# The small experts' gate and up product once for two large experts, with 416 columns, behind a down projection

### What does this kernel compute?

```python
x = x + _L0_xattn_ref(_layernorm(x, axis=-1), ctx_2048, mask_BxS2_bk0)
x = x + _L0_attn_ref(_layernorm(x, axis=-1), w_q, w_k, w_v, w_o)
x = x + _L0_ffn_ref(_layernorm(x, axis=-1), gate_w, Wg, Wu, Wd, cWg, cWu, cWd)

HIDDEN, NUM_EXPERTS, TOP_K, MOE_INTER, GROUP, NUM_CHUNK, CHUNK_INTER, SMALL_SCALE = 512, 32, 4, 192, 2, 16, 128, 0.05
def _moe(x2d, Wg, Wu, Wd, cw):
    g = jnp.einsum('th,ehi->eti', x2d, Wg)
    u = jnp.einsum('th,ehi->eti', x2d, Wu)
    a = jax.nn.silu(g) * u * cw.T[:, :, None]
    return jnp.einsum('eti,eih->th', a, Wd)
w, sel = _routing(x, gate_w)                                                     # the best 4 of 32
cw_large = jnp.zeros((T, NUM_EXPERTS), x.dtype).at[rows, sel].add(w)
cw_small = jnp.zeros((T, NUM_CHUNK), x.dtype).at[rows, sel // GROUP].add(w)      # a chunk for two experts
large = _moe(x, Wg, Wu, Wd, cw_large)
small = _moe(x, cWg, cWu, cWd, cw_small)
return (large + SMALL_SCALE * small).reshape(B, S, H)
```

### What was edited?

The gathered rows of both experts of a pair now lie side by side in one tile, so that the chunk's gate and up products are made once for a pair, with 416 columns. They are made in the pair's first step, behind the down projection of the expert before; the large expert's 36 matmuls stay where they were. The chunk's activation gets a tile (`aTc`), semaphores and functions of its own on ACT and DVE, and those stand at the end of the pair's first step, behind `y_out`. The chunk uses the PSUM banks `pair[:, 1]` and `vl`. The number of down projections and their matmuls stay.

```diff
@@ -222,18 +222,22 @@
         dn = [[sb(f"dn_{part}{n}", [P, 2, D], F32R) for part in ("hi", "lo")] for n in range(2)]
         cgu = [[sb(f"cgu_{part}{n}", [P, 2, NC, CI], F32R) for part in ("hi", "lo")] for n in range(2)]
         cdn = [[sb(f"cdn_{part}{n}", [P, D], F32R) for part in ("hi", "lo")] for n in range(2)]
-        xT = [[sb(f"xT_{part}{n}", [P, NC, CAP], F32R) for part in ("hi", "lo")] for n in range(2)]
-        aT = [[sb(f"aT_{part}{n}", [P, 3, 2 * P], F32R) for part in ("hi", "lo")] for n in range(2)]
+        xT = [sb(f"xT_{part}", [P, NC, 2, CAP], F32R) for part in ("hi", "lo")]
+        aT = [[sb(f"aT_{part}{n}", [P, 2, 2 * P], F32R) for part in ("hi", "lo")] for n in range(2)]
+        aTc = [[sb(f"aTc_{part}{n}", [P, 2, 2 * P], F32R) for part in ("hi", "lo")] for n in range(2)]
         xg = [ctx_sb[:, n, 0:2, :] for n in range(2)]
         y_sb = [ctx_sb[:, n, 2:4, :] for n in range(2)]
-        act_g = sp_sb[:, :, :].rearrange("p h k -> p (h k)")[:, 0:3 * CAP].rearrange("p (k n) -> p k n", k=3)
...
+        act_a = probs_buf[:, H * S:H * S + 4 * CAP].rearrange("p (k n) -> p k n", k=4)
         idx = [sb(f"idx{n}", [P, 2, 2], I32) for n in range(4)]
         back = [sb(f"back{n}", [P, 2, 2], I32) for n in range(4)]
+        rows_ps = tpair[:, :, :].rearrange("p a b -> p (a b)").rearrange("p (c n) -> p c n", c=NC)
         g_bank = [xb, pair[:, 0, :], pair[:, 1, :]]
+        pair_bank = [pair[:, 1, 0:2 * CAP], vl[:, 0:2 * CAP]]
         y_bank = [qo, ko]
         names_b = ("xT_full xhi_done xlo_done whi_done wlo_done gu_done silu_done mul_done dhi_done dlo_done ahi_done "
-                   "alo_done y0_full y1_full y0_done y1_done").split()
+                   "alo_done y0_full y1_full y0_done y1_done pair_gu_done pair_silu_done pair_mul_done pair_ahi_done "
+                   "pair_alo_done").split()
         sg = {n: sem(n) for n in names_b}
         gu_loaded = [sem("gu_loaded0"), sem("gu_loaded1")]
         d_loaded = [sem("d_loaded0"), sem("d_loaded1")]
@@ -879,9 +883,8 @@
                 pe.wait_ge(gathered[x.par], (x.half + 1) * (2 * DMA))
                 pe.wait_ge(sg["xlo_done"], x.e + CREDIT)
                 for c in range(NC):
-                    o = (c % 2) * CAP
-                    nc.tensor.transpose(tp[c // 2][:, o:o + P], xg[x.par][:, 0, c::NC], ident[:, :])
-                    last = nc.tensor.transpose(tp[c // 2][:, o + P:o + CAP], xg[x.par][0:CAP2, 1, c::NC],
+                    nc.tensor.transpose(rows_ps[:, c, 0:P], xg[x.par][:, 0, c::NC], ident[:, :])
+                    last = nc.tensor.transpose(rows_ps[:, c, P:CAP], xg[x.par][0:CAP2, 1, c::NC],
                                                ident[0:CAP2, 0:CAP2])
                 last.then_inc(sg["xT_full"], 1)
 
@@ -896,23 +899,36 @@
             def gate_up(x):
                 pe.wait_ge(sg["xlo_done"], x.e + 1 + CREDIT)
                 pe.wait_ge(sg["wlo_done"], x.e + 1 + CREDIT)
-                w, cw, xs = gu[x.par], cgu[x.pair_par], xT[x.par]
+                w = gu[x.par]
 
                 parts = [[lambda p, c, s=s: w[p][:, c, s * P:(s + 1) * P] for s in range(2)],
-                         [lambda p, c: w[p][:, c, 2 * P:3 * P]],
-                         [lambda p, c, s=s: cw[p][:, s, c, :] for s in range(2)]]
+                         [lambda p, c: w[p][:, c, 2 * P:3 * P]]]
                 for j, group in enumerate(parts):
-                    pe.wait_ge(sg["mul_done"], x.e * 3 + (j + 1 + 3 * CREDIT - 3))
+                    pe.wait_ge(sg["mul_done"], x.e * 2 + (j + 1 + 2 * CREDIT - 2))
                     for s, lhsT in enumerate(group):
                         dst = g_bank[j][:, s * CAP:(s + 1) * CAP]
                         for c in range(NC):
                             for n, (pw, px) in enumerate(PARTS):
-                                last = nc.tensor.matmul(dst, lhsT(pw, c), xs[px][:, c, :],
+                                last = nc.tensor.matmul(dst, lhsT(pw, c), xT[px][:, c, x.par, :],
                                                         start=(c == 0 and n == 0), stop=(c == NC - 1 and n == 2))
                     last.then_inc(sg["gu_done"], 1)
 
+            def pair_gate_up(x):
+
+                pe.wait_ge(sg["xlo_done"], x.e + 2 + CREDIT)
+                pe.wait_ge(sg["pair_mul_done"], x.half + CREDIT)
+                cw = cgu[x.pair_par]
+                for s in range(2):
+                    for c in range(NC):
+                        for n, (pw, px) in enumerate(PARTS):
+                            last = nc.tensor.matmul(pair_bank[s], cw[pw][:, s, c, :],
+                                                    xT[px][:, c, :, :].rearrange("p a n -> p (a n)"),
+                                                    start=(c == 0 and n == 0), stop=(c == NC - 1 and n == 2))
+                last.then_inc(sg["pair_gu_done"], 1)
+
             def down(x):
                 pe.wait_ge(sg["alo_done"], x.e + 1 + CREDIT)
+                pe.wait_ge(sg["pair_alo_done"], x.half + 1 + CREDIT)
                 pe.wait_ge(sg["dlo_done"], x.e + 1 + CREDIT)
                 down_block(x, 0).then_inc(sg["y0_full"], 1)
                 with pe.If(more_than_128(x)):
@@ -922,14 +938,14 @@
                     pe.sem_inc(sg["y1_full"], 1)
 
             def down_block(x, blk):
-                a, w, cw = aT[x.par], dn[x.par], cdn[x.pair_par]
+                a, w, ac, cw = aT[x.par], dn[x.par], aTc[x.pair_par], cdn[x.pair_par]
                 pe.wait_ge(sg[f"y{blk}_done"], x.e + CREDIT)
                 tokens = slice(blk * P, (blk + 1) * P)
 
 
                 terms = [(a[pa][:, 0, tokens], w[pw][:, 0, :]) for pa, pw in PARTS]
                 terms += [(a[0][:, 1, tokens], w[part][:, 1, :]) for part in range(2)]
-                terms += [(a[pa][:, 2, tokens], cw[pw][:, :]) for pa, pw in PARTS]
+                terms += [(ac[pa][:, x.par, tokens], cw[pw][:, :]) for pa, pw in PARTS]
                 for n, (lhsT, rhs) in enumerate(terms):
                     last = nc.tensor.matmul(y_bank[blk][:, :], lhsT, rhs, start=(n == 0), stop=(n == len(terms) - 1))
                 return last
@@ -943,6 +959,8 @@
                 gate_up(x)
                 if x.ahead(-1) is not None:
                     down(x.ahead(-1))
+                if x.first_of_pair:
+                    pair_gate_up(x)
 
             experts(pe, step)
             down(Expert(E // 4 - 1, 3))
@@ -1055,15 +1073,14 @@
...
 
             def rows_hi(x):
                 act.wait_ge(sg["xT_full"], x.e + 1 + CREDIT)
-                act.wait_ge(sg["gu_done"], (x.e - 1 + CREDIT) * 3)
-                copy(xT[x.par][0][:, :, :].rearrange("p (a c) n -> p a (c n)", a=2),
-                     tpair[:, :, 0:2 * CAP]).then_inc(sg["xhi_done"], 1)
+                act.wait_ge(sg["gu_done"], (x.e - 1 + CREDIT) * 2)
+                act.wait_ge(sg["pair_gu_done"], x.half + CREDIT)
+                copy(xT[0][:, :, x.par, :], rows_ps[:, :, 0:CAP]).then_inc(sg["xhi_done"], 1)
 
             def gu_hi(x):
                 act.wait_ge(gu_loaded[x.par], (x.half + 1) * (2 * DMA))
@@ -1080,11 +1097,15 @@
 
             def silu(x):
 
-                act.wait_ge(sg["gu_done"], (x.e + CREDIT) * 3 + 1)
-                act.wait_ge(sg["mul_done"], (x.e + CREDIT) * 3)
+                act.wait_ge(sg["gu_done"], (x.e + CREDIT) * 2 + 1)
+                act.wait_ge(sg["mul_done"], (x.e + CREDIT) * 2)
                 silu_large(CAP).then_inc(sg["silu_done"], 1)
-                act.wait_ge(sg["gu_done"], (x.e + CREDIT) * 3 + 3)
-                nc.scalar.activation(act_g[:, 2, :], g_bank[2][:, 0:CAP], ACT.Silu).then_inc(sg["silu_done"], 1)
+
+            def pair_silu(x):
+                act.wait_ge(sg["pair_gu_done"], x.half + 1 + CREDIT)
+                act.wait_ge(sg["pair_mul_done"], x.half + CREDIT)
+                nc.scalar.activation(act_g[:, 2:4, :].rearrange("p k n -> p (k n)"), pair_bank[0],
+                                     ACT.Silu).then_inc(sg["pair_silu_done"], 1)
 
             def d_hi(x):
                 act.wait_ge(d_loaded[x.par], (x.half + 1) * (3 * DMA))
@@ -1097,8 +1118,12 @@
                 last.then_inc(sg["dhi_done"], 1)
 
             def a_hi(x):
-                act.wait_ge(sg["mul_done"], (x.e + CREDIT) * 3 + 3)
-                copy(aT[x.par][0][:, :, 0:CAP], act_a).then_inc(sg["ahi_done"], 1)
+                act.wait_ge(sg["mul_done"], (x.e + CREDIT) * 2 + 2)
+                copy(aT[x.par][0][:, :, 0:CAP], act_a[:, 0:2, :]).then_inc(sg["ahi_done"], 1)
+
+            def pair_a_hi(x):
+                act.wait_ge(sg["pair_mul_done"], x.half + 1 + CREDIT)
+                copy(aTc[x.pair_par][0][:, :, 0:CAP], act_a[:, 2:4, :]).then_inc(sg["pair_ahi_done"], 1)
 
             def y_out(x):
                 act.wait_ge(sg["y0_full"], x.e + 1 + CREDIT)
@@ -1119,6 +1144,9 @@
                 a_hi(x)
                 if x.ahead(-1) is not None:
                     y_out(x.ahead(-1))
+                if x.first_of_pair:
```

(64 more changed lines are left out.)

### Where does the old version spend its time?

How to read it: one execution, slowest core, us unless ns; L and a number is a source line. 1 busy time by engine, 2 the same in 40 slices (tenths; PEclk the granted TensorE clock), 3 DMA queues, 4 the chain that set the end, 5 groups by cost and what they waited for, 6 DMA issues and landing times.

```text
span 669.1 us, 14608 instructions
## 1 busy us (share of the span) xinstructions
PE 582.2 (87%) x5118; PEld 501.3 (75%) x5119; DVE 425.1 (64%) x837; ACT 277.9 (42%) x464; POOL 259.8 (39%) x211
## 2 busy tenths in 40 slices
PE   4899898989889896129999999999999999999860
PEld 3687584857576573129999999999999999999740
DVE  2645848576665736667866766677767877767410
ACT  2431222313131211216665655566665776656310
POOL 5001031220303032242656564656666665665230
PEclk9999999999899898659999999999999999999995
DMA  8603030302111000646998989887998999996644
GB/s 305 225 2 113 1 114 2 112 25 87 43 69 47 0 33 1 204 124 157 246 255 219 246 187 242 202 208 195 274 231 218 236 209 261 248 246 116 162 66 142
DMA packets 95066, 101.56 MB, mean 152 GB/s; under 512 B 27853, under 2 KB 61645, under 8 KB 95008
## 3 DMA queue, kind: packets, MB, share of 16 engines
q1 hardware_dynamic: 81280, 78.36, 39.8%
q0 software_dynamic: 13760, 22.86, 18.2%
HBM read 87.75 MB, written 21.02 MB: 163 GB/s over the span
## 4 chain that ended last, share of the span: by engine, by line
PE 58%; issue 22%; DVE 6%; POOL 5%; DMA 5%; ACT 1%; SPq 1%; POOLq 0%; DVEq 0%; ACTq 0%
PE pair L910 18%; PE bank L934 13%; PE bank L910 12%; POOL list_scratch L569 3%; PE tpair L883 3%; PE tpair L682 3%; PE bank L740 3%; PE bank L709 2%; DMA x_scratch<-ctx_sb,back 2%; PE tpair L884 1%; POOL rstd L519 1%; POOL x_scratch L607 1%; DMA ctx_sb<-xn_scratch,idx 1%; DMA mask_u<-in_mask_BxS_bk_dram 1%; PE bank L732 1%
## 5 line engine op out<-in xcount | busy, mean ns | idle before, releaser
L607 POOL DMA_INDIRECT x_scratch<-ctx_sb,back x64 | 125.9, 1967 | 119.2 <-issue 48.1
L594 POOL DMA_INDIRECT ctx_sb<-xn_scratch,idx x64 | 77.2, 1207 | 32.3 <-issue 25.4
L519 POOL TENSOR_TENSOR rstd<-vare,neghalf 128x1 f32<-128x1 f32 x24 | 13.6, 567 | 189.4 <-DVE vare L1156 189.1
L910 PE MATMUL bank<-xT_hi,gu_hi 128*128 128x208 f32 x256 | 72.5, 283 | 0.0
L910 PE MATMUL bank<-xT_lo,gu_hi 128*128 128x208 f32 x256 | 71.2, 278 | 0.0
L910 PE MATMUL pair<-xT_lo,cgu_hi 128*128 128x208 f32 x256 | 70.7, 276 | 0.0
L910 PE MATMUL bank<-xT_hi,gu_lo 128*128 128x208 f32 x256 | 70.7, 276 | 0.0
L910 PE MATMUL pair<-xT_hi,cgu_lo 128*128 128x208 f32 x256 | 70.1, 274 | 0.0
L910 PE MATMUL pair<-xT_hi,cgu_hi 128*128 128x208 f32 x256 | 69.8, 273 | 0.0
L1401 DVE TENSOR_TENSOR dn_lo<-wvT,dn_hi 128x1024 fp32r<-128x1024 f32 x32 | 39.4, 1232 | 25.8 <-ACT cdn_hi L1096 17.3
L910 PEld LDWEIGHTS bank<-xT_hi,gu_hi 128*128 128x128 f32 x256 | 50.1, 196 | 0.0
(11 more groups left out here) (218 smaller groups left out, 1553.7 us busy)
## 6 DMA issues: line engine op xcount, KB each, us to landing
wvT<-in_L_ffn_Wd_dram SPq DMA_DIRECT2D x33, 256.0 KB, 4.6
wvT<-in_L_ffn_Wd_dram SPq DMA_DIRECT2D x66, 128.0 KB, 5.3
ctx_sb<-in_ctx_dram SPq DMA_DIRECT2D x8, 1024.0 KB, 5.2
wqT<-in_L_ffn_Wg_dram SPq DMA_DIRECT2D x17, 384.0 KB, 4.9
wqT<-in_L_ffn_Wu_dram SPq DMA_DIRECT2D x17, 384.0 KB, 6.8
wkT<-in_L_ffn_Wg_dram SPq DMA_DIRECT2D x16, 384.0 KB, 4.8
wkT<-in_L_ffn_Wu_dram SPq DMA_DIRECT2D x16, 384.0 KB, 5.8
woT<-in_L_ffn_cWg_dram SPq DMA_DIRECT2D x17, 256.0 KB, 5.8
```

Of the source, the lines that this page charges most:

```text
L519: nc.gpsimd.tensor_tensor(rstd[:, col:col + 1], vare[:, col:col + 1], neghalf[:, :], ALU.pow).then_inc(sig[f"{n}_rstd"], 1)
L594: return nc.gpsimd.indirect_dma_start(dst, None, xn_dram, bass.IndirectOffsetOnAxis(ap=at, axis=0), bounds_check=B * S - 1, oob_is_err=False)
L607: return nc.gpsimd.indirect_dma_start(acc_dram, bass.IndirectOffsetOnAxis(ap=at, axis=0), src, None, compute_op=ALU.add)
L910: last = nc.tensor.matmul(dst, lhsT(pw, c), xs[px][:, c, :], start=(c == 0 and n == 0), stop=(c == NC - 1 and n == 2))
```

### How long did it take before?

| | before |
|---|---|
| time, median of 3 runs | 672.76 us |
| the profiled execution's own time | 670.99 us |
| its span on the core | 669.1 us |
| mean granted TensorE clock | 0.955 |
| PE busy, PEld (weight loads) busy | 582.2 us, 501.3 us |
| DVE busy, ACT busy, POOL busy | 425.1 us, 277.9 us, 259.8 us |
| 480 to 600 us: PE, DVE, ACT busy of 120 us | 120.00, 88.85, 75.89 us |
| 480 to 600 us: granted clock, DMA engines' busy share | 1.00, 0.94 |

### Faster or slower?

The edit saved 1.5% of the run time.

| | before | changed |
|---|---|---|
| time, median | 672.04 us (4 runs) | 661.75 us (4 runs, 661.08 to 663.67) |
| ratio to the kernel before | | 0.985 (95% interval 0.9823 to 0.9877) |
| the profiled execution's own time; its span | 670.99; 669.1 us | 663.67; 661.3 us |

The account below looks back on a forecast made before the run. PE alone was taken to bound the experts stage. Wider chunk matmuls gaining 11 to 13 us, less 6 to 9 us of stalls, gave 669 us, with a range of 659 to 680 us.

Parts of the forecast that it names:

- Direction and mechanism: Experts stage: wider chunk matmuls save 11 to 13 us on PE, stalls behind ACT and DVE lose 6 to 9 us.
- The gain's size: Chunk products on PE: 24 x 0.195 us replace 48 x 0.112 us, 0.7 us a pair, 11 us over 16 pairs.
- a straight line: Matmul cost between 208 columns (0.112 us) and 512 columns (0.234 us), estimated as 0.195 us for 416 columns.
- The forecast's remark: Chunk matmuls on PE: the gain could be some us more if the weight load makes 208 columns dear.
- The stalls' size: PE stalls about 1.1 us in pairs whose first expert has one down block, roughly half of 16: 8 or 9 us.
- Where the stall comes from: Behind the chunk's product: activation, next rows, weights and chunk weights on ACT and DVE take 8.6 us, plus 0.4 us multiplication.
- The strongest way to the other side: Longer ACT and DVE chain stalls PE near 1.5 us every pair, 24 us against 12: 684 us; slower had 0.26.
- the new order: Experts stage: ACT and DVE hold the chunk's activation back until the long product ends, giving back 6 to 9 us.

Follow-up runs that it names:

- the second trace: Trace of the changed kernel measured once more with nothing edited: 660.5 us, ratio 0.9834 to the kernel before.
- the changed kernel's first trace: Trace from the changed kernel's first measurement: median 661.75 us, ratio 0.985 to the kernel before; the profiled execution took 663.67 us.

### Why was the prediction right, and which terms were off?

- **Direction and mechanism.** Forecast was a gain on PE from fewer, wider chunk matmuls, partly given back by stalls of the longer chain on ACT and DVE: 669 us, 659 to 680. Measured were 661.75 us, and 660.5 us on another occasion: inside the range, but near its lower end, with a gain of 10 to 12 us where the forecast's centre had 4 us. The main cause of the gain is the width: with the wide products made as two of 208 columns each and everything else as changed, the kernel took 673.23 us, the time of the kernel before (ratio 1.0014, 0.9992 to 1.0036).
- **The gain's size.** The forecast drew a straight line through 208 and 512 columns and had 0.195 us for 416 and 11 us in all. The trace has 0.188 us; 24 of them are 4.5 us where 48 took 5.36 us, 0.84 us a pair and 13.5 us in 16. A straight line was the wrong form, since 208 columns already pay more than their columns: the kernel before, with its chunk in products of 104 columns, took 755.51 us, and these started 0.11 us apart just like those of 208. So each pair of weight load and matmul has a floor, and the change goes through it half as often. The forecast's remark that the gain would be more if the weight load makes 208 columns dear fits this; that it is the load, and not another cost of each matmul, no run here separates. The Trainium skill, "TensorE: Matmul & The Clock Gate", section "LDWEIGHTS (loading the stationary operand)", gives the time of a weight load in ns as the number of columns of the weights over 1.2, by which an estimate for 128 columns is 107 ns. The 111 ns between the starts in these traces agree.
- **The stalls' size.** This is the term that was most off: 1.1 us in about half of the pairs, 8 to 9 us in all. Measured were 0.7 us in five pairs, 3.6 us. The chain ended 8.3 us behind the wide product, not 9.0, PE's own work in that stretch was 7.7 us, not 7.9, and only five pairs have one down block at that place; the forecast took half of 16 without counting them in the trace.
- **A gain that the forecast does not have** lies at the end of the stage. The last expert's activation no longer holds the chunk's part, so that PE waits 1.1 us for it and not 1.8 us, and the granted clock does not fall behind that wait as it did in the kernel before; the last down projections took 6.9 us in place of 9.2 us. In the second trace 13.5 us from the width, plus 2.3 us here, less 3.4 us of stalls and a wait for rows is the 12.4 us by which the stage got shorter; in the first, 2.7 us were lost again in one pair, mostly to gathered rows that came late. All three misses (gain too small, stalls too large, this one left out) lie on the same side.
- **Where the stall comes from** was right: with the chunk's weight parts taken out of the chain, all five were gone and PE's stage lasted 322.9 us in place of 326.3. Alone this made the kernel only 0.6 us faster, measured beside the changed one, since it also let SyncE send the third expert's weights ahead of the second expert's gathered rows, which then took 6.15 us to land and not 3.97. With those loads held until the rows were there, they landed in 2.21 us and the kernel took 655.92 us (ratio 0.9764, 0.9741 to 0.9787); the changed kernel with the same hold took 661.86 us.
- **The strongest way to the other side**, stalls of 1.5 us in every pair, did not come: with two down blocks in between PE has 1.8 us more work and never waited.
- **What the forecast did not weigh** is what the order does for y. It called the new order a cost only; at 208 columns, where the width is out of it, the order cost 3.7 us in stalls and gave 2.3 us back at the last down projections. With the wide chunk ahead of the down projection on all engines the kernel took 667.78 us, 6 us more than changed. With y scaled behind the chunk's activation on ACT and DVE it took 670.94 us, and 662.88 us when only the last pair had y ahead: there y's semaphore releases the loads of the lists, the overflow rows and the last adds. So the order that costs the stalls also has y early, which in the last pair alone is worth 7 us. For the chunk first on all engines, that the late adds and gathers are the cause is read from the trace and not shown by a run of its own.

### What carries over to other kernels?

Look at the distance between matmul starts at two widths before costing a matmul: where it doesn't fall with the columns, a fixed cost of each weight load and matmul sets it, and the same weights should meet more columns. Count in the trace how often the case of a stall occurs before multiplying it. When a long piece is put ahead of others in an engine's list, follow each semaphore it delays to the queues of SyncE and GpSimd, above all in the last round, where a load or an add that waits has nothing behind which it could hide. And an edit that frees one engine earlier may send a bulk load ahead of a small gather that PE needs first: look at who is released, not only at who stops waiting.

### What did the hardware show beyond that?

- At the stage's start a gather of the second expert's rows landed in 2.2 us with no weights' load under way, in 3.97 us with a load of 768 KB issued at the same time, and in 6.15 us with that load issued 1.2 us ahead.
- Where PE waited 2.9 us for rows (chunk first on all engines), the granted clock fell from 1.00 to 0.70 and then 0.50, the level of 1.2 GHz, in the next two stretches of 2 us, and the large product took 5.60 us in place of 4.09. So this wait of 2.9 us cost another 1.5 us. The wait of 1.8 us near the end of the kernel before had such an aftermath too, 1.6 us over the 16 matmuls behind it. The length alone does not decide: behind a wait of 2.0 us in the changed kernel's first trace the clock stayed at 1.00 and the product took 4.09 us, and behind the stalls of 0.7 us it took 4.11 us. Columns: from and to, us, busy of PE, PEld, DVE, ACT, POOL, clock, DMA share, GB/s.

```profile
553.00:557.00 4.00, 1.12 (x6) 0.58 (x4) 1.68 (x3) 1.23 (x2) 2.09 (x2) 1.00 1.09 309
557.00:559.00 2.00, 2.00 (x12) 2.00 (x13) 0.00 (x0) 0.48 (x1) 1.70 (x2) 0.70 1.08 221
559.00:561.00 2.00, 2.00 (x12) 2.00 (x11) 1.02 (x1) 2.00 (x3) 1.39 (x2) 0.50 1.13 204
```
